# Linear attention with the router's statistics and scaled rows of a batch made within the batch ahead; softmax attention with the mask of the maxima's pass added on VectorE

**Profiler page.** How to read it: one execution, slowest core, us unless ns; L and a number is a source line. 1 busy time by engine, 2 the same in 40 slices (tenths; PEclk the granted TensorE clock), 3 DMA queues, 4 the chain that set the end, 5 groups by cost and what they waited for, 6 DMA issues and landing times. The chain is left out here.

```text
span 1731.1 us, 28226 instructions
## 1 busy us (share of the span) xinstructions
PE 1561.7 (90%) x10024; PEld 1302.6 (75%) x10024; DVE 885.3 (51%) x1890; ACT 594.5 (34%) x1220; POOL 499.2 (29%) x375
## 2 busy tenths in 40 slices
PE   2589999989999779999999999976599999999997
PEld 1477777867776567878878788865488888888886
DVE  6575676665664265464564554565233333333332
ACT  0014443434445333242333332311133333333333
POOL 4322213112200042342443432301133333333332
PEclk9689999999999879999999999996799999999999
DMA  2553254243250134343343442010682222222221
GB/s 68 105 106 82 54 89 103 52 83 95 51 91 14 63 108 127 111 128 107 131 116 109 142 107 49 18 25 13 237 257 38 39 38 38 39 39 38 38 37 25
DMA packets 96240, 138.84 MB, mean 80 GB/s; under 512 B 10880, under 2 KB 61824, under 8 KB 96112
## 3 DMA queue, kind: packets, MB, share of 16 engines
q1 hardware_dynamic: 76720, 106.89, 22.9%
q0 software_dynamic: 19392, 30.16, 10.1%
HBM read 79.18 MB, written 57.28 MB: 79 GB/s over the span
## 5 line engine op out<-in xcount | busy, mean ns | idle before, releaser
L1863 PE MATMUL ps<-W,xT 128*128 x1206 | 319.0, 400 | 8.5 <-DMA W<-w_scratch 8.5
L533 DVE TENSOR_REDUCE negm<-ps 128x1 f32<-128x512 f32 (+3 forms) x384 | 220.5, 598 | 111.8 <-PE ps L361 110.2
L455 ACT ACTIVATE prob<-ps 128x512 f32<-128x512 f32 x320 | 189.3, 600 | 226.0 <-PE ps L388 223.0
L1863 PEld LDWEIGHTS ps<-W,xT 128*128 128x128 f32 x1206 | 214.7, 190 | 43.6 <-issue 8.9
L1959 DVE TENSOR_TENSOR h<-sl,ps 128x256 f32<-128x256 f32 x201 | 84.6, 421 | 284.8 <-ACT sl L1929 284.8
L1838 POOL DMA_INDIRECT out<-yo,qs x67 | 106.2, 1586 | 308.6 <-ACT yo L1941 292.9
L358 PE MATMUL ps<-kp,qs 128*128 128x512 f32 (+3 forms) x512 | 166.1, 370 | 27.2 <-DMA kp<-qk_scratch 15.8
L1929 ACT ACTIVATE sl<-ps 128x256 f32<-128x256 f32 x201 | 77.0, 383 | 250.5 <-PE ps L1863 250.5
L358 PEld LDWEIGHTS ps<-kp,qs 128*128 128x128 f32 x512 | 93.4, 198 | 84.8 <-issue 49.4
L382 PE MATMUL ps<-qs,kp 128*128 128x512 f32 (+3 forms) x512 | 137.6, 332 | 1.5 <-DMA qs<-negT 1.5
L78 PE MATMUL ps<-W,hT 128*128 x402 | 129.9, 323 | 0.1
(11 more groups left out here) (260 smaller groups left out, 3557.2 us busy)
## 6 DMA issues: line engine op xcount, KB each, us to landing
W<-w_scratch SPq DMA_DIRECT2D x72, 256.0 KB, 5.8
qk_scratch<-qk SPq DMA_DIRECT2D x24, 512.0 KB, 2.8
qs<-qk_scratch SPq DMA_DIRECT2D x96, 128.0 KB
rt<-in_L_ffn_w SPq DMA_DIRECT2D x24, 384.0 KB, 4.6
w_scratch<-whi SPq DMA_DIRECT2D x24, 384.0 KB, 2.6
w_scratch<-wlo SPq DMA_DIRECT2D x24, 384.0 KB, 2.9
kp<-qk_scratch SPq DMA_DIRECT2D x96, 64.0 KB
x_sb<-in_L_attn_x POOLq DMA_DIRECT2D x8, 512.0 KB, 6.2
```

The costliest lines, as they stand in the source:

```text
L455: nc.scalar.activation(o, w, ACT.Exp, scale=HD ** -0.5).then_inc(exp_done, 1)
L533: nc.vector.tensor_reduce(dst, src, AX, ALU.max, negate=True).then_inc(max_evac, 1)
L1863: last = nc.tensor.matmul(ps[:, HB + s % 3, :], l, r, start=(n == 0), stop=(n == 5))
```

**Old kernel.**

| | us |
|---|---|
| median of three runs | 1731.2 |
| profiled execution, its time | 1732.83 |
| its span | 1731.1 |
| TensorE busy | 1561.7 (90%) |
| VectorE busy | 885.3 (51%) |
| ScalarE busy | 594.5 (34%) |
| GpSimd busy | 499.2 (29%) |
| maxima's reductions (L533, VectorE), 384 | 220.5 |
| mask products of the maxima (L361, TensorE), 384 | 98.9 |
| mask products of the exponents (L388, TensorE), 320 | 89.3 |

**Reference program.**

```python
xn = layernorm(x)
x + linear_attention(xn) + ffn(xn)

# linear_attention: 16 heads of 64; qf = relu((xn @ Wq) @ proj) + 1e-6, kf alike
kv = einsum('bhnf,bhnd->bhfd', kf, v);  k_sum = kf.sum(axis=-2)
out = einsum('bhnf,bhfd->bhnd', qf, kv) / (einsum('bhnf,bhf->bhn', qf, k_sum) + 1e-6)
out @ Wo + bo

# ffn: softmax attention, then a mixture of experts
r = xn + causal_attention(rmsnorm(xn, g1))   # 16 heads of 16, 4 kv heads, rotary, softmax
r + moe(rmsnorm(r, g2))                      # 4 experts, top 2, hidden 768, silu gate
```

**Change tried.** In the softmax stage the mask product of the maxima's pass is gone. VectorE adds a causal row of zeros and mask while it takes the maximum, with one combined instruction per head, writes the sum back to PSUM and the maximum (not negated) to a tile of 16 columns per block; the sign is turned when the transposed maxima are evicted. The exponent pass keeps its mask product, its operands now bf16. The loop over the middle batches is unrolled. In the linear stage the router's statistics of batch b+1 are made in four pieces between the query evictions of batch b, its rows are stored and scaled there too, and those of batch 0 are made ahead of the program.

```diff
--- before.py
+++ after.py
@@ -96,8 +96,8 @@
         def sem(name):
             return ctx.enter_context(nc.semaphore(name))
 
-        identr = sb("identr", [P, 2, P], F32R)
-        maskr = sb("maskr", [P, 2, P], F32R)
+        identb = sb("identb", [P, 2, P], BF16)
+        maskb = sb("maskb", [P, P], BF16)
         cos = sb("cos", [P, S])
         sin = sb("sin", [P, S])
         g1c = sb("g1c", [P, KT])
@@ -120,13 +120,14 @@
         rc = sb("rc", [P, 3, S])
         rs = sb("rs", [P, 3, S])
         raw = rc[:, 0:KT, :]
-        mask = rs[:, 0, 0:P]
+        causal = sb("causal", [P, S])
+        mask = causal[:, S - P:S]
         qk = sb("qk", [P, 2, 3, S], F32R)
         qs = [sb(f"qs{i}", [P, NU, S], F32R) for i in range(2)]
         kp = [sb(f"kp{i}", [P, 2, NKV, S], F32R) for i in range(2)]
         v32 = [sb(f"v32{i}", [P, NJ, NKV, 32]) for i in range(2)]
         vnew = sb("vnew", [P, NJ, NKV, HD])
-        negm = sb("negm", [P, NJ, P])
+        maxs = sb("maxs", [P, NJ, NH])
         negT = sb("negT", [NH, S], F32R)
         prob = sb("prob", [P, 2, 4, 1280])
         oT = sb("oT", [P, 2, S])
@@ -167,6 +168,7 @@
         shift_loaded = sem("shift_loaded")
         exp_psum = sem("exp_psum")
         exp_done = sem("exp_done")
+        causal_zero = sem("causal_zero")
         pv_done = sem("pv_done")
         pv_evac = sem("pv_evac")
         ot_psum = sem("ot_psum")
@@ -355,10 +357,9 @@
                         pe.wait_ge(max_evac, NM_ * m + i - 2)
                     w, nh = (j + 1) * P, len(heads)
                     for x, a in enumerate(heads):
-                        nc.tensor.matmul(ps[:, MAXB + i % 3, x * w:(x + 1) * w], qs[par][:, n, j * P:(j + 1) * P],
-                                         kp[par][:, a, n // 2, 0:w], start=(x == 0), stop=False)
-                    diag = ps[:, MAXB + i % 3, 0:nh * w].rearrange("p (a k) -> p a k", k=w)[:, :, w - P:w]
-                    nc.tensor.matmul(diag, identr[:, 0, :], maskr[:, 0:nh, :], start=False, stop=True).then_inc(max_psum, 1)
+                        last = nc.tensor.matmul(ps[:, MAXB + i % 3, x * w:(x + 1) * w], qs[par][:, n, j * P:(j + 1) * P],
+                                                kp[par][:, a, n // 2, 0:w], start=(x == 0), stop=(x == nh - 1))
+                    last.then_inc(max_psum, 1)
                 elif what == "shift":
 
                     pe.wait_ge(front_evac, NF * ((f if f is not None else B - 1) + 1))
@@ -366,7 +367,7 @@
                         pe.wait_ge(shift_evac, m)
                     pe.wait_ge(max_evac, NM_ * (m + 1))
                     for j in range(NJ):
-                        last = nc.tensor.transpose(ps[:, FRONT, j * P:(j + 1) * P], negm[:, j, :], ident[:])
+                        last = nc.tensor.transpose(ps[0:NH, FRONT, j * P:(j + 1) * P], maxs[:, j, :], ident[:])
                     last.then_inc(shift_psum, 1)
                 elif what == "exp":
                     i = 5 * n + k
@@ -385,7 +386,7 @@
                         at += w
                     tiles = ps[:, banks[i % len(banks)], :].rearrange("p (c q) -> p c q", q=P)
                     diag = tiles[:, 0:starts[-1] + 1:max(starts[-1], 1), :]
-                    nc.tensor.matmul(diag, maskr[:, 0, :], identr[:, 0:len(starts), :], start=False, stop=True).then_inc(exp_psum, 1)
+                    nc.tensor.matmul(diag, maskb[:], identb[:, 0:len(starts), :], start=False, stop=True).then_inc(exp_psum, 1)
                 elif what in ("pv", "pv_last"):
                     b, vp = quad_batch(what, e, t, par)
                     if k == 0:
@@ -524,18 +525,19 @@
                     j, heads = MUNITS[k]
                     i = 6 * n + k
                     dve.wait_ge(max_psum, NM_ * m + i + 1)
+                    if first(m) and i == 0:
+                        dve.wait_ge(causal_zero, 1)
                     w = (j + 1) * P
-                    src = ps[:, MAXB + i % 3, 0:w * len(heads)].rearrange("p (a k) -> p a k", k=w)
-                    if len(heads) == 2:
-                        dst = negm[:, j, n:n + NU + 1:NU]
-                    else:
-                        dst = negm[:, j, heads[0] * NU + n:heads[0] * NU + n + 1]
-                    nc.vector.tensor_reduce(dst, src, AX, ALU.max, negate=True).then_inc(max_evac, 1)
+                    for x, a in enumerate(heads):
+                        scores = ps[:, MAXB + i % 3, x * w:(x + 1) * w]
+                        last = nc.vector.tensor_tensor_reduce(scores, scores, causal[:, S - w:S], 1.0, -3.0e38, ALU.add, ALU.max,
+                                                              maxs[:, j, a * NU + n:a * NU + n + 1])
+                    last.then_inc(max_evac, 1)
                 elif what == "shift":
                     dve.wait_ge(shift_psum, m + 1)
                     if not first(m):
                         dve.wait_ge(shift_loaded, 32 * m)
-                    nc.vector.tensor_copy(negT[:], ps[0:NH, FRONT, :]).then_inc(shift_evac, 1)
+                    nc.vector.tensor_scalar(negT[:], ps[0:NH, FRONT, :], -1.0, None, ALU.mult).then_inc(shift_evac, 1)
                 elif what in ("ot", "ot_last"):
                     b, _ = quad_batch(what, e, t, par)
                     dve.wait_ge(ot_psum, NQ * b + n + 1)
@@ -566,8 +568,8 @@
             dve.wait_ge(ident_loaded, 16 * 2)
             dve.wait_ge(consts_loaded, 16 * 3)
             for c in range(2):
-                nc.vector.tensor_copy(identr[:, c, :], ident[:])
-                last = nc.vector.tensor_copy(maskr[:, c, :], mask)
+                last = nc.vector.tensor_copy(identb[:, c, :], ident[:])
+            last = nc.vector.tensor_copy(maskb[:], mask)
             last.then_inc(weights_ready, 1)
             dve.wait_ge(weights_loaded, 16 * 4)
             for kt in range(KT):
@@ -620,10 +622,10 @@
             nc.gpsimd.tensor_tensor(inv[:].rearrange("p a j -> p (a j)"), vin[:].rearrange("p a j -> p (a j)"),
                                     mhalf[:], ALU.pow).then_inc(roots_ready, 1)
             if first(f):
+                nc.gpsimd.memset(causal[:, 0:S - P], 0.0).then_inc(causal_zero, 1)
                 nc.gpsimd.memset(ones, 1.0)
                 for i in range(2):
                     nc.gpsimd.memset(v32[i][:], 0.0)
-                nc.gpsimd.memset(negm[:], 0.0)
                 pool_prep.link(pool, nc.gpsimd.memset(zrow[:], 0.0))
                 for i in range(2):
                     nc.gpsimd.memset(v32[i][:, :, :, HD:HD + 1], 1.0)
@@ -647,8 +649,7 @@
             part(eng, 1, 0, None, None, 0)
             part(eng, 2, 1, 0, None, 1)
             part(eng, 3, 2, 1, 0, 0)
-            with eng.Fori(1, B // 2 - 1) as i:
-                m = 2 * i + 1
+            for m in range(3, B - 1, 2):
                 part(eng, m + 1, m, m - 1, m - 2, 1)
                 part(eng, m + 2, m + 1, m, m - 1, 0)
             part(eng, None, B - 1, B - 2, B - 3, 1)
@@ -1296,7 +1297,6 @@
         SCALE_AFTER = ((), (), (), (0, 1, 2), (3,), (4, 5, 6), (7,), ())
 
         def dve_part(dve, b, n):
-            dve_rstats(dve, b)
             for j in range(NJ):
                 if j == 1 and not first(b):
                     dve_rdt(dve, b - 1)
@@ -1362,6 +1362,8 @@
                 query(p)
                 if n is None:
                     dve_table(dve, p - 4)
+                else:
+                    dve_rstats(dve, n, p - 4)
             for i in range(NKW):
                 if i == 1 and n is not None:
                     dve_turn(dve, n)
@@ -1371,22 +1373,27 @@
 
 
 
-        def dve_rstats(dve, b):
-            n_steps.start(b)
-            dve.wait_ge(r1_ready, b + 1)
-            for j in range(NJ):
-                last = nc.vector.bn_stats(st3[:, j, :], r1[:, j, :])
-            n_steps.link(dve, last)
-
-            nc.vector.memset(pad[:], 0.0)
-            for j in range(NJ):
-                last = nc.vector.bn_aggr(mv3[:, j, :], st3[:, j, :])
-            n_steps.link(dve, last)
-            mean, var = (mv3[:, :, i:i + 1].rearrange("p j o -> p (j o)") for i in range(2))
-            n_steps.link(dve, nc.vector.tensor_tensor(ms[:], mean, mean, ALU.mult))
-            nc.vector.scalar_tensor_tensor(out=ms[:], in0=ms[:], scalar=RMS_EPS, in1=var,
-                                           op0=ALU.add, op1=ALU.add).then_inc(ms_ready, 1)
-            n_steps.end()
+        def dve_rstats(dve, b, part):
+            if part == 0:
+                n_steps.start(b)
+                dve.wait_ge(r1_ready, b + 1)
+            if part < 2:
+                for j in (2 * part, 2 * part + 1):
+                    last = nc.vector.bn_stats(st3[:, j, :], r1[:, j, :])
+                if part == 1:
+                    n_steps.link(dve, last)
+
+                    nc.vector.memset(pad[:], 0.0)
+            elif part == 2:
+                for j in range(NJ):
+                    last = nc.vector.bn_aggr(mv3[:, j, :], st3[:, j, :])
+                n_steps.link(dve, last)
+            else:
```

(26 more changed lines are left out.)

**Outcome.** The kernel now needs 1.7% less time.

The kernel after takes 1701.63 us, the median of four runs (1698.94 to 1702.83), against 1732.25 us before, in runs beside each other: a ratio of 0.9825, 95% interval 0.9808 to 0.9843. It is 30.6 us faster. The profiled execution took 1698.94 us with a span of 1697.1.

The account below looks back on a forecast made before the run. The prediction took TensorE to set the softmax stage's pace, with VectorE becoming nearly co-limiting. It summed 20 us for softmax, 12 for the linear stage and 4 for casts and loop to 36 us, forecasting 1695 us, range 1670 to 1723.

Parts of the forecast that it names:

- TensorE bounds the softmax stage: Softmax stage: TensorE sets the pace, busy 60.64 of 62.50 us in a steady batch, VectorE 41.66.
- A mask product costs 0.14 us with its weight change, 7.7 us per batch at most: Softmax maxima: 48 mask products leave TensorE, 0.14 us each at 128 columns, 0.20 at 256; at most 7.7 us per batch.
- VectorE pays 2.2 us per batch for split maxima and 0 to 0.14 for each read-out, and becomes nearly co-limiting: Softmax maxima: 16 more VectorE instructions cost 2.2 us per batch, each of 64 combined ones 0 to 0.14 us more.
- the 44 to 53 that were allowed: Softmax stage: VectorE's work rises to 44 to 53 us of a batch of about 58.
- 5 us for the first batch: First softmax batch: no exponent work lies between the maxima, VectorE already limits, so 5 us are taken off the gain.
- 20 us for the softmax stage without the loop: Softmax stage: seven batches save 25 us, less 5 for the first batch, giving 20 us.
- the 3.5 forecast: Softmax stage: a saving of 3.5 us per batch, taken for seven batches.
- 12 us for the linear stage, out of 16 us of waits: Linear stage: TensorE waits 10.6 us for kf evictions and 5.4 for scaled rows; 12 us of gain taken.
- 4 us for smaller casts and the loop: Smaller casts in the preparation and the unrolled loop give perhaps 4 us.
- The rival of a combined instruction that takes half as long again: Softmax maxima: combined instruction takes half as long again as a plain reduction; time near 1740 us; chance of slower 0.08.
- Its batch of 64 us: Softmax stage, in the case of the slow combined instruction: VectorE limits every batch at about 64 us.

**Why the prediction came out near, and which of its terms were off.**

The main cause of the 30.6 us is that three costs on TensorE's path went: the columns of the mask products of the maxima, the back edge of a loop, and waits for work ahead of the key evictions. Each was timed in a kernel of its own. Built up in this order and measured beside each other, the medians are: the kernel before 1731.1 us; with the router's statistics and scaled rows made a batch ahead, 1721.1 (10.0 us); with the loop of the softmax stage unrolled too, 1713.2 (7.9 us); with the mask of the maxima added on VectorE and the other mask product in bf16, the whole change, 1701.6 (11.6 us). Putting the old linear stage back into the whole change gives 1717.5 us, so that part is worth 15.9 us there: the parts do not add up in any order.

**TensorE bounds the softmax stage.** Right. Before, its records covered 61.5 of 63.6 us of a steady batch, and after, 57.2 of 61.1, with VectorE at 45.8.

**A mask product costs 0.14 us with its weight change, 7.7 us per batch at most.** This step failed on its size. With the products taken away and VectorE's work left as it was before, a batch went from 63.15 to 60.14 us, 3.0 us for 48 products (2.8 by the mean of five batches), or 0.06 us each. The change of weights behind a score product is paid whatever comes next: in the kernel before a mask product began 0.26 us after a 384-column score product, and in the kernel after the next score product begins 0.26 us after one. What went are the columns, 0.06 us for 128 of them, 3.8 us per batch, and TensorE gave 1.0 of that back in longer waits for VectorE (1.8 to 2.8 us). Narrowing both mask products to bf16 took 6.4 us of weight-load time from a batch and 0.2 us from its length, so those loads were hidden.

**VectorE pays 2.2 us per batch for split maxima and 0 to 0.14 for each read-out, and becomes nearly co-limiting.** The read-out exists, 140 ns each in its records, and VectorE's busy time of a batch rose from 42.3 to 45.8 us, inside the 44 to 53 that were allowed. By its total VectorE is not near a limit, at 75% of the batch, but it does hold TensorE up where one hands over to the other: TensorE waited 3.8 us of a steady batch for it, against 1.8 in the kernel with the loop unrolled and both masks in bf16. Leaving the mask and the read-out away took 9.5 us more off the time: by the profiles 1.0 us in a steady batch and 2.7 ahead of the first eviction, where nothing else lies between the maxima, and some of it in stretches where the kernels do not differ. The prediction had taken 5 us for the first batch; from its first reduction to the eviction of its transposed maxima it took 39.7 us, against 38.6 before.

**20 us for the softmax stage without the loop.** In the stage itself the seven batches took 16 to 18 us less than in the kernels with the loop unrolled (430.1 and 431.9 to 413.9), of which a steady batch gave 2.0 (63.15 to 61.1), not the 3.5 forecast, and the second batch 4. In the time less arrived: 11.6 us beside the new linear stage (1713.2 to 1701.6) and 12.5 beside the old one (1730.0 to 1717.5). In the first of these pairs, the stretch between the two stages took 2.7 us more after the change (85.5 to 88.2) at a granted clock of 0.86 instead of 0.92, and what follows the linear stage 2.9 more. Why the clock differed there was not isolated. The steady batch was missed by the product's price; what was lost behind the stage the prediction did not have.

**12 us for the linear stage, out of 16 us of waits.** With that part alone the kernel took 1721.1 us, 10.0 us less, so the size was near; the mechanism explains only part of it. The waits for key evictions and scaled rows, 20.0 us between the first and the last eviction of keys, went to 1.7, but TensorE then waited 7.6 us for ScalarE's value evictions in the whole change, and 11.6 us with the linear part alone. That new wait behind the old one is what the prediction left out. With the linear part alone the linear stage became only 4.2 us shorter (481.3 to 477.1); 6.2 us came in the stretch ahead of it, where the same matmuls ran at a granted clock of 0.90 instead of 0.83, and no run shows whether the change brought that. Behind the unrolled softmax stage the linear stage itself became 17.2 us shorter (489.3 to 472.1). So a total near 12 is partly luck.

**4 us for smaller casts and the loop.** Too little, and it hid an interaction. The back edge of the loop held TensorE for 3.7 us and lowered its clock after that; the batch with it took 69.0 us, its neighbours 63.6. Unrolled by itself the kernel took 1730.2 us, no measurable gain: the softmax stage was 7 us shorter and the old linear stage 8 us longer, with 24.5 us of waits instead of 20.0 and a slightly lower clock. With the linear part in place, unrolling gave 7.9 us. All three kernels with the old linear stage behind an unrolled softmax stage have it at 485 to 489 us, against 481 behind the looped one. Why it is longer there was not isolated; it stays open. The longer waits for the scaled rows, 2.7 us, are part of it, and the linear change takes those away.

**The sum.** 36 us were forecast, 30.6 measured: 20 for the mask was 11.6, 12 for the linear part was 10, and 4 for the rest was 8. The errors partly cancelled, which is luck. The rival of a combined instruction that takes half as long again did not come: 706 ns against 686, and 140 for the read-out, which overlaps in part. Its batch of 64 us was not added up from terms; half as long again for the reductions and 2.2 us for the split give 58 us of VectorE, and with 64 read-outs of 0.14 us, 67.

**What to carry to other kernels.**

Price a matmul that is to go by what will stand at its place: the weight change of the matmul in front is paid by the next one too, and what was saved here is the columns alone, 0.06 us of 128 columns, less the 1 us per batch by which TensorE then waited longer for VectorE. Where a change takes one wait away, look for the engine that finishes just behind it, and expect a part of the gain to stop there. A gain in one stage can be lost in the next when that stage waits on transfers and handoffs, so time combinations of parts and not only each alone.

**What the runs showed of the hardware.**

A combined add and maximum over PSUM and SBUF with its result written back costs VectorE 706 ns for 128x512 elements, beside 686 to 690 ns for a plain reduction; its scalar result is an instruction of its own, of 140 ns. A loop's back edge left TensorE without an instruction for 3.7 us, at a granted clock of 0.63 in the 6.4 us behind it, and the first matmul behind it took 0.79 us where such a one takes 0.45 at full clock. A bf16 weight load has a record of 0.10 us where an fp32 one has 0.19, and narrowing 88 of them per batch gave 0.2 us of 63.3, as the loads were hidden.
